# A shifted-window attention block: the values product of two bands in one group, and another order of work on all engines

**Profile.** The page is one execution under the profiler, slowest core; times in us unless marked ns, Lnnn a source line. Parts: engine busy times, 40 slices in busy tenths (PEclk is TensorE's granted clock), DMA queues, the critical chain, the costliest instruction groups (busy, mean ns, idle before and its releaser), DMA issues.

```text
span 3273.7 us, 121784 instructions
## 1 busy us (share of the span) xinstructions
PE 3117.6 (95%) x51984; PEld 2750.4 (84%) x51984; DVE 2814.3 (86%) x7463; ACT 2283.0 (70%) x4478; POOL 1316.7 (40%) x775
## 2 busy tenths in 40 slices
PE   5999999999999999999999999999999999999998
PEld 4888888888888888888888888888888888888887
DVE  6888888888888888888888888888888888888885
ACT  3667766776777677767776777677767776776675
POOL 2344434443444444344434443444344434443442
PEclk9999999999999999999999999999999999999999
DMA  1111111111111111111111111111111111111110
GB/s 51 34 32 37 36 33 32 37 37 32 32 36 37 32 34 35 37 32 36 33 37 32 36 32 37 32 37 32 37 32 37 34 35 32 37 34 34 32 27 22
DMA packets 217584, 111.95 MB, mean 34 GB/s; under 512 B 15094, under 2 KB 216790, under 8 KB 217046
## 3 DMA queue, kind: packets, MB, share of 16 engines
q1 hardware_dynamic: 216899, 104.14, 12.4%
q10 hardware_dynamic: 147, 0.02, 0.0%
HBM read 52.73 MB, written 51.38 MB: 32 GB/s over the span
## 4 chain that ended last, share of the span: by engine, by line
DVE 43%; ACT 30%; PE 16%; issue 10%; SPq 0%; POOL 0%; DMA 0%; DVEq 0%; POOLq 0%; ACTq 0%
DVE stream L620 9%; DVE scores L600 8%; DVE row_max L603 8%; ACT hT L460 7%; DVE xn L588 6%; DVE raw L566 5%; ACT L482 5%; ACT qd L444 4%; PE psum L771 4%; ACT probsT L406 4%; PE psum L729 4%; DVE row_sum L613 4%; PE psum L773 3%; PE psum L772 3%; ACT xT L425 2%
## 5 line engine op out<-in xcount | busy, mean ns | idle before, releaser
L858 PE MATMUL psum<-wfc,hT 128*112 128x128 f32 x7168 | 835.6, 274 | 1.0 <-ACT hT L460 0.7
L858 PEld LDWEIGHTS psum<-wfc,hT 128*112 128x112 f32 x7168 | 797.8, 177 | 8.3 <-ACT hT L460 1.0
L356 POOL TENSOR_TENSOR probs<-probs,row_inv 128x784 f32<-128x784 f32 x256 | 389.4, 1521 | 987.1 <-DVE row_inv L615 987.1
L460 ACT ACTIVATE hT<-psum,bias_h 128x392 f32<-128x392 f32 x1024 | 598.8, 605 | 71.1 <-PE psum L773 70.7
L406 ACT ACTIVATE probsT<-psum 128x512 f32<-128x512 f32 x512 | 281.5, 613 | 484.7 <-PE psum L745 484.7
L588 DVE TENSOR_SCALAR xn<-x_in,mean,rstd 112x128 f32<-112x128 f32 x896 | 466.0, 587 | 1.8 <-POOL rstd L376 1.7
L368 POOL TENSOR_TENSOR stream<-stream,brow_fc 112x896 f32<-112x896 f32 x128 | 267.3, 2088 | 485.6 <-DVE xn L588 485.6
L771 PE MATMUL psum<-x2T_hi,wfc_hi 128*128 128x392 f32 x1024 | 448.7, 438 | 2.6 <-DVE x2T_lo L638 1.5
L400 ACT ACTIVATE probs<-scores 128x784 f32<-128x784 f32 x256 | 224.0, 875 | 210.0 <-DVE scores L605 210.0
L444 ACT ACTIVATE qd<-psum,bias_q,parity_one 128x392 f32<-128x392 f32 x512 | 318.4, 674 | 59.0 <-PE psum L773 55.8
L773 PE MATMUL psum<-x2T_lo,wfc_hi 128*128 128x392 f32 x1024 | 348.5, 340 | 0.0
(11 more groups left out here) (78 smaller groups left out, 5869.6 us busy)
## 6 DMA issues: line engine op xcount, KB each, us to landing
x_in<-in_x SPq DMA_DIRECT2D x224, 168.0 KB
out<-stream SPq DMA_DIRECT2D x224, 168.0 KB
x_in<-in_x SPq DMA_DIRECT2D x224, 17.5 KB
out<-stream SPq DMA_DIRECT2D x224, 17.5 KB
x_in<-in_x SPq DMA_DIRECT2D x224, 10.5 KB
out<-stream SPq DMA_DIRECT2D x224, 10.5 KB
x_in<-in_x SPq DMA_DIRECT2D x32, 96.0 KB
out<-stream SPq DMA_DIRECT2D x32, 96.0 KB
```

What stands on the lines that cost most here:

```text
L356: pool.tensor_tensor(p, p, r.unsqueeze(2).to_broadcast([128, 2 * WINDOWS, N]), ALU.mult).then_inc(probs_normed, 1)
L460: act.activation(hT[:, chunk, band * BAND:(band + 1) * BAND], tok_psum(FC1 + n)[:, 0:BAND], ACT.Gelu, bias=bias_h[:, chunk:chunk + 1]).the ...
L858: last = pe.matmul(tok_psum(FC2 + h)[0:TOK, (t - t0) * C:(t - t0 + 1) * C], hT[:, chunk, t * TOK:(t + 1) * TOK], wfc2[:, chunk, :], start= ...
```

**Timings so far.**

- time, median of 3 (lowest, highest): 3276.84 us (3275.57, 3277.97)
- the profiled execution: 3275.45 us, span 3273.7 us
- PE, PEld busy: 3117.6 us (95%), 2750.4 us (84%)
- DVE busy: 2814.3 us (86%)
- ACT busy: 2283.0 us (70%)
- POOL busy: 1316.7 us (40%)
- the 16 DMA engines: q1, which carries the tokens, 12.4% of their time
- granted clock of TensorE: 0.999 of full speed

**Reference program.**

```python
shortcut = x
h = roll(layer_norm(x, g1, b1), (-3, -3))           # over rows and columns
q, k, v = split(windows(h) @ w_qkv + b_qkv)         # windows: 64 an image, 49 tokens each
attn = (q * 32 ** -0.5) @ k.T + bias + mask         # per head, 49 x 49
attn = softmax(attn)
h = roll(unwindow((attn @ v) @ w_proj + b_proj), (3, 3))
x = shortcut + h
h2 = layer_norm(x, g2, b2)
out = x + gelu(h2 @ w_fc1 + b_fc1) @ w_fc2 + b_fc2  # 512 hidden channels
```

**Patch.**

- The two products of probabilities and values in a round, of 64 matmuls each and each followed by a copy of its own, become one group of 128 matmuls. Its O of both bands lies in the two shared banks (392 columns of each), and one `copy_o` of four ACT instructions, of the same shape as before, empties both banks and signals once at its end.
- Scores of band 1 are made in one part of the round, scores of band 0 (for the next step) about a third of a round apart from it, on the other side of it than before.
- Q and K now both use one of the shared banks, V the other.
- The transposes of the probabilities and their copies take 113 rows and columns (64 + 49) in place of 128.
- Every engine's order of operations is new. The pipeline reaches three steps ahead and two back, so a launch has 133 rounds in place of 132. Semaphores are split by band, half or chunk, and many waits are stated only in the first or last rounds.

Each operation otherwise keeps its shape and its count. The diff, cut to what is spoken of: of `step` only the new orders are shown, for GpSimd, ScalarE, VectorE and TensorE in turn; the old ones are in the listing above.

```diff
+LEAD, LAG = 3, 2
...
+    steps = images * STEPS
+    def has(k):
+        return 0 <= k < steps
+    def upto(k):
+        return min(k, steps - 1) + 1
+    def run_steps(step):
+        for n in range(-LEAD, steps + LAG):
+            step(n)
...
+        V_BANK, Q_BANK, K_BANK = (1, 1), (0, 0), (0, 0)
+        def qkvo_psum(bank):
+            return psum[:, QKVO_BANK + bank, :]
         def o_psum(parity):
-            return psum[:, QKVO_BANK + parity, 0:PAIRS * N]
+            return psum[:, QKVO_BANK + parity, 0:BANDS * PAIRS * N]
         def scores_psum(band):
             return psum[:, S_BANK + 2 * band:S_BANK + 2 * band + 2, 0:BAND]
-        def tok_psum(use):
-            return psum[:, TOK_BANK + use % 2, :]
...
+            def step(n):
+                if has(n - 2):
+                    if n >= steps - 1:
+                        wait(pool, xn2_ready[0], upto(n - 2))
+                    add_row(n - 2, stream, brow_fc2, x1_biased)
+                if has(n - 1):
+                    wait(pool, var2_ready, upto(n - 1))
+                    power(rstd2, ve2, rstd2_ready)
+                if has(n):
+                    wait(pool, inv_ready[0], upto(n))
+                    normalise_probs(0)
+                    wait(pool, inv_ready[1], upto(n))
+                    normalise_probs(1)
+                if has(n + 3):
+                    wait(pool, var1_ready, upto(n + 3))
+                    power(rstd1, ve1, rstd1_ready)
+                if has(n + 2):
+                    wait(pool, x_loaded[(n + 2) % STEPS], dma_count((n + 2) % STEPS, (n + 2) // STEPS))
+                    if has(n - 2):
+                        wait(pool, out_stored[(n + 2) % STEPS], dma_count((n + 2) % STEPS, (n - 2) // STEPS))
+                    if n >= steps - 3:
+                        wait(pool, out_added[1], upto(n - 2))
+                    add_row(n + 2, x_in, brow_proj, x_biased)
+            run_steps(step)
...
+            def copy_probsT(k, band):
+                rows = HALF + N
                 for f in range(2):
-                    wait(act, probsT_made, at.count(4, 2 * band + f + 1))
-                    act.activation(probsT[:, band, f, :, :, :].rearrange("p a q n -> p (a q n)"),
-                                   psum[:, S_BANK + 2 * band + f, :], ACT.Copy).then_inc(probsT_copied, 1)
-            def copy_o(at, band):
-                wait(act, o_made, at.count(2, band + 1))
-                image = oT[:, :, band, :].rearrange("c i (a w j) -> c w a i j", w=2, j=WIN)
+                    wait(act, probsT_made[band], 2 * upto(k - 1) + f + 1)
+                    act.activation(probsT[:, band, f, :, :, :].rearrange("p a q n -> p a (q n)")[:, :, 0:rows],
+                                   psum[:, S_BANK + 2 * band + f, :].rearrange("p (a n) -> p a n", a=PAIRS)[:, :, 0:rows],
+                                   ACT.Copy).then_inc(probsT_copied[band], 1)
+            def copy_o():
                 for parity in range(2):
-                    last = act.activation(image[:, parity, :, :, :],
-                                          o_psum(parity).rearrange("c (a i j) -> c a i j", i=WIN, j=WIN), ACT.Copy)
+                    for band in range(BANDS):
+                        made = o_psum(parity)[:, band * PAIRS * N:(band + 1) * PAIRS * N]
+                        image = oT[:, :, band, :].rearrange("c i (a w j) -> c w a i j", w=2, j=WIN)
+                        last = act.activation(image[:, parity, :, :, :],
+                                              made.rearrange("c (a i j) -> c a i j", i=WIN, j=WIN), ACT.Copy)
                 last.then_inc(o_copied, 1)
-            def copy_x(at, h):
...
+            def step(n):
+                if has(n):
+                    copy_probsT(n, 1)
+                if has(n - 1):
+                    wait(act, fc1_made[0], upto(n - 1))
+                    gelu(0)
+                    wait(act, fc1_made[1], upto(n - 1))
+                    gelu(1)
+                    wait(act, fc1_made[2], upto(n - 1))
+                    gelu(2)
+                if has(n):
+                    wait(act, o_made, upto(n))
+                    copy_o()
+                if has(n - 1):
+                    wait(act, fc1_made[3], upto(n - 1))
+                    gelu(3)
+                    wait(act, fc1_made[6], upto(n - 1))
+                    gelu(6)
+                if has(n + 1):
+                    wait(act, q_made[1], upto(n + 1))
+                    copy_q(1)
+                if has(n - 1):
+                    wait(act, fc1_made[5], upto(n - 1))
+                    gelu(5)
+                if has(n + 1):
+                    wait(act, k_made[1], upto(n + 1))
+                    copy_k(1)
+                if has(n - 1):
+                    wait(act, fc1_made[4], upto(n - 1))
+                    gelu(4)
+                    wait(act, fc1_made[7], upto(n - 1))
+                    gelu(7)
+                if has(n + 2):
+                    wait(act, xT_made[0], upto(n + 2))
+                    copy_x(n + 2, 0)
+                if has(n + 1):
+                    if n < 0:
+                        wait(act, scores_shifted[0], upto(n + 1))
+                    exp(0)
+                if has(n + 2):
+                    wait(act, xT_made[1], upto(n + 2))
+                    copy_x(n + 2, 1)
+                    wait(act, xT_copied[1], upto(n + 2))
+                    round_x(n + 2, 1)
+                if has(n + 1):
+                    wait(act, scores_shifted[1], upto(n + 1))
+                    exp(1)
+                    wait(act, v_made[0], upto(n + 1))
+                    copy_v()
+                    wait(act, gelu_loaded, upto(n))
+                    load_gelu_table()
+                if has(n + 2):
+                    wait(act, k_made[0], upto(n + 2))
+                    copy_k(0)
+                if has(n):
+                    wait(act, x2T_made[0], upto(n))
+                    copy_x2(0)
+                if has(n + 1):
+                    copy_probsT(n + 1, 0)
+                if has(n):
+                    wait(act, x2T_made[1], upto(n))
+                    copy_x2(1)
+                if has(n + 2):
+                    wait(act, q_made[0], upto(n + 2))
+                    copy_q(0)
+            run_steps(step)
...
+            def step(n):
+                if has(n + 1):
+                    if n < 2:
+                        wait(dve, rstd1_ready, upto(n + 1))
+                    if n < 1:
+                        wait(dve, xT_made[1], upto(n))
+                    normalise(xn1, x_in[:, (n + 1) % STEPS, :, :], mean1, rstd1, xn1_ready, 1)
+                if has(n - 2):
+                    wait(dve, x2T_copied[0], upto(n - 2))
+                    split_x2(0)
+                    wait(dve, x2T_copied[1], upto(n - 2))
+                    split_x2(1)
+                if has(n):
+                    if n < 1:
+                        wait(dve, xT_rounded[1], upto(n))
+                    split_x(n, 1)
+                if has(n - 1):
+                    wait(dve, v_made[1], upto(n - 1))
+                    copy_v()
+                if has(n + 1):
+                    normalise(xn1, x_in[:, (n + 1) % STEPS, :, :], mean1, rstd1, xn1_ready, 0)
+                if has(n + 2):
+                    wait(dve, raw1_done, upto(n + 2))
+                    mean_var(raw1, part1, mean1, ve1, raw1_done, parts1_done, stats1_done, var1_ready, upto(n + 2))
+                if has(n):
+                    wait(dve, scores_made[0], upto(n))
+                    if n == 0:
+                        make_bias_rel()
+                    shift_scores(n, 0)
+                if has(n - 1):
+                    wait(dve, proj_made[1], upto(n - 1))
+                    add_to_stream(n - 1, 1, residual_added)
+                    wait(dve, proj_made[0], upto(n - 1))
+                    add_to_stream(n - 1, 0, residual_added)
+                    wait(dve, residual_added[0], upto(n - 1))
+                    stats2(n - 1)
+                    wait(dve, raw2_done, upto(n - 1))
+                    mean_var(raw2, part2, mean2, ve2, raw2_done, parts2_done, stats2_done, var2_ready, upto(n - 1))
+                if has(n):
+                    wait(dve, scores_made[1], upto(n))
+                    shift_scores(n, 1)
+                if has(n - 1):
+                    wait(dve, rstd2_ready, upto(n - 1))
+                    normalise(xn2, stream[:, (n - 1) % STEPS, :, :], mean2, rstd2, xn2_ready, 1)
+                if has(n):
+                    wait(dve, exp_done[0], upto(n))
+                    inverse_sums(n, 0)
+                    wait(dve, exp_done[1], upto(n))
+                    inverse_sums(n, 1)
+                if has(n - 2):
+                    wait(dve, fc2_made[0], upto(n - 2))
+                    if n >= steps + 1:
+                        wait(dve, x1_biased, upto(n - 2))
+                    add_to_stream(n - 2, 0, out_added)
+                if has(n - 1):
```

(183 more changed lines are left out.)

494 lines of the change are left out of this document (121 added, 373 removed).

**Predicted.** TensorE was taken to set the pace, at 25.13 us a round. Less 60 us of waiting, 13 for a tile change and 15 for transposes, plus 8 for a 133rd round, 3277 became 3197 us, between 3125 and 3272.

**Effect.** The kernel now needs 4.2% less time.

The kernel after takes 3139.26 us (3138.33 to 3140.98, 4 runs) against 3277.4 us before on the same chips. The ratio is 0.9578, with a 95% interval of 0.9561 to 0.9594: 4.2% faster, 138 us. The forecast was 3197 us, 80 us faster.

A forecast was written before the change was run, and what follows sets the result against it.

The forecast's parts named there:

- recurring waits removed: TensorE's waits for DVE additions before transposes of x, probability copies before attend, O copy before Q: 120 us, 0.94 a round.
- new wait for the residual addition: Products behind the projection wait for two residual additions in a row; with other new waits, about 60 us saved net.
- TensorE's own work: One change between small and full tiles fewer, 13 us, and transposes of 113 rows and columns, 15 us.
- its three waits: Before transposes of x, attend and Q of band 1: groups idle 54.4, 34.1 and 31.2 us, together 120 us.
- about half of the waiting comes back: New places to wait, at the O copy and behind the projection, leave about half, 60 us, saved net.
- one change between kinds of matmul: Second attend gone, so one change between small and full tiles fewer: 0.1 us a round, 13 us.
- The term for the shorter transposes: Probability transposes with 113 in place of 128 rows and columns: at most 0.19 us a round, counted as 15 us.
- DVE would keep 2 us spare: DVE, busy 22.22 of 25.44 us, would still have about 2 us a round spare, not much for own waits.
- The strongest way to end slower: DVE and PE coupled more tightly: all 0.94 us a round of waiting stays, 0.3 added; about 3295 us.

**Why the prediction was right in direction and too small.**

**Main cause.** The change is faster because the new order of work takes away the waits that recurred in each round, and because in it TensorE's own matmuls follow each other more closely. Cutting short the three operations that those waits ended on, in the kernel before, brought it from 3276.7 to 3122.3 us: that, 154 us, is what the waits were worth. The new order has one wait of its own, which stood for 0.67 us in the rounds that have it. The larger term is the matmuls: the same 406 of a round take 22.88 us in place of 23.90, which is 131 us over the launch. Pauses for the instruction stream give 59 us back. It isn't the joining of attend by itself: with attend split in two again but the new order kept, the kernel took 3144.8 us, against 3139.3 with everything; with attend joined but the old order kept, it took 3415.5 against 3277.7.

The sum of a round, in us, from starts in the timelines:

| | predicted | measured |
|---|---|---|
| recurring waits removed | -0.94 | -1.22 (25.13 to 23.90, with the three operations cut short) |
| new wait for the residual addition | +0.47 | +0.67 in a round without a pause |
| TensorE's own work | -0.22 | -1.02 (23.90 to 22.88) |
| pauses of the instruction stream, and the lower clock behind some | 0 | +0.46 (23.55 to 24.01, mean) |
| sum | -0.69 | -1.11 |

Times 128 rounds, and with 7 us for the longer start and end (8 were predicted), this is -135 us, against -138 measured and -80 predicted. The measured time lies within the range of 3125 to 3272 us, and that owes something to luck: without the pauses, which the prediction didn't have, it would have been some 3080 us, below the range.

**That TensorE sets the pace and its three waits lie on the path** was right, and stronger than said: cutting the waits of the kernel before shortened it by more than their idle time. The step failed in size, since idle time in the rows is counted from the modelled end of a pipelined matmul. 0.81 us of idle time in a round stood for 1.22 us.

**That about half of the waiting comes back** was close for the rounds without a pause, where 0.67 of 1.22 us does. But the wait occurs in 58 of the 128 rounds, so the mean is some 0.3 us a round; that a pause gives DVE time to catch up would explain it, but isn't shown. From the start of the projection to the fc1 product behind it is 2.14 us with the wait of 0.45 us and 1.47 us in a round without it. It is the place that the prediction named, the residual additions behind the projection.

**That TensorE's own work changes by 28 us in all** is the step that failed most. Waits aside, a round's matmuls take 22.88 us (a round of 23.55 less its wait of 0.67) in place of 23.90 (the kernel before with the three operations cut short), which is 131 us over the launch. From start to start in the two orders without their waits (medians over rounds): one attend group in place of two 1.31 against 1.60 us (predicted 0.1 us less); fc2 in one stretch 6.11 against 6.31; the transposes of x and of the normed stream in two stretches 1.41 against 1.66; the eight fc1 products 5.00 against 5.25; projection 1.47 against 1.59; values 1.73 against 1.84; the transposes of the probabilities 1.55 against 1.66. The scores take the same, Q and K 0.30 us more.

The prediction counted one change between kinds of matmul and no other. Counted in the timelines (fc1 and the split products of Q and K as one kind), a round of the old order has 21 changes, of the new one 17. Inside a group the starts lie equally far apart in both, 109 ns in values, fc2 and projection, 180 ns in split products (three matmuls that make up one product); only in the transposes of the probabilities the distance falls from 109 to 97 ns, 0.17 us a round. Nearly all the rest, some 0.85 us, lies at or just behind changes: from the last matmul of attend to a transpose of x it is 253 ns, and the second matmul of a split product starts 280 ns after the first behind another kind. Of this some 0.2 us is a wait in the old order that fell on a weight load, for DVE's split of the normed stream, and that the kernel with three operations cut short still had. The old order also ran 14 separate waits and signals a round on TensorE, the new one none in its steady rounds; with six of them gone from the old order the kernel took 3270.0 us against 3276.3, and the kernel without recurring waits 3116.5 against 3122.3, so those six are worth 0.07 us a round. That the changes and neighbours make up what is left is read from the starts; no run changed the neighbours alone, so it isn't shown by an experiment.

The term for the shorter transposes was right in size: alone in the old order they gave 11 us, predicted 15.

**That DVE would keep 2 us spare** failed. DVE is busy for 23.19 us in a window of 24.20, although its instructions are the same. The subtraction of the row maxima from the scores of band 0 takes 2.54 us where it took 0.97, since GpSimd's addition of the input bias runs as it starts; before, that addition ran beside the normalisation. Over the launch the subtractions grow by 198 us and the normalisations fall by 80. The wait of 0.67 us stands behind this subtraction. That it would go if the subtraction ran free is argued from the timelines only; cutting GpSimd's other addition down left the subtraction at 2.55 us and the time unchanged.

Timeline of DVE, and below it of POOL, of the kernel after:

```profile
1716.55 2.54 DVE L576 TENSOR_TENSOR scores<-scores,row_max 128x784 f32<-128x784 f32 x1
1719.02 1.14 DVE L590 TENSOR_TENSOR stream<-psum,stream 112x384 f32<-112x384 f32 x2
...
1716.15 2.11 POOL L321 TENSOR_TENSOR stream<-x_in,brow_proj 112x896 f32<-112x896 f32 x1
```

**What was not foreseen** is a pause. Attend as one group of 128 small matmuls is 256 instructions in 1.3 us, with 64 matmuls of scores shortly ahead. TensorE then stands still in more than half of the rounds, 77 us in all, without waiting for a semaphore, and goes on 1.2 to 1.7 us after a block of instructions has landed. With one wide product put between the halves of attend the pauses were 19 us; with the wide product between scores and attend taken away they were 116 us and the kernel took 3230.5 us. So the group, with the scores placed shortly ahead of it, gives back some 59 us of what the new order gains.

The strongest way to end slower that the prediction named, that all waits stay and DVE's late work adds 0.3 us a round, did not occur. The run that did end slower, with attend joined in the old order, kept its waits and had 0.75 us a round added (25.88 against 25.13), but by ACT's copies: TensorE waited 101 us for the transposed x, and pauses came on top.

**What to carry to other kernels.**

Where an engine works through a fixed order, first cut short what its recurring waits end on, and time that: it prices those waits, which the idle time of pipelined matmuls understated here (0.81 us idle for 1.22 us). Look at the waits of the weight load too: one of 0.2 us showed only there. Where matmuls of different kinds alternate, count the changes between kinds before an order is chosen; here four fewer in a round went with some 0.85 us less. A product that seems only in the way may be what covers a copy of a PSUM bank; look at both neighbours before it is moved. Joining small matmuls to one group saves changes, but 128 of them with 64 more shortly ahead ran the instruction stream dry: count instructions per microsecond, and look in the trace for idle time that ends on no semaphore and returns at a fixed count of instructions.

**What the runs showed of the hardware.**

- TensorE can run out of instructions at the end of a block of 256. Pauses of up to 2.6 us came where 128 small matmuls had started within 1.2 to 3.0 us (in the kernel after and in three others: attend in two parts, scores next to attend, attend joined in the old order), at one place modulo 256 instructions in the kernel after; in the steady rounds of the kernel before, where 128 in a row take 4.5 us or more, there are none. All 191 pauses of these four kernels end 1.2 to 1.7 us after a packet of 16 KiB on the instruction queue has landed. The Trainium skill, "Runtime: NRT & Kernel Launch", section "Instruction fetch mechanics", says that an engine's instructions are refilled in blocks of 16 KiB, 256 instructions, while the current one runs. The place modulo 256 and the size of the packets agree. The same section holds the fetch to be hidden by the rate of issue; here the measurement decides against that, with 77 us of pauses in the kernel after and 116 in the denser one.
- A second wait on TensorE, an instruction of its own, costs about 10 ns (6 to 8 us for 750 of them).
- After a pause of this kind the granted clock may fall from 2.4 to 1.2 GHz (0.51 in the window of 1094.0 to 1097.5 us, behind a pause of 1.8 us). In the kernel with scores and attend together the mean clock was 0.981, which cost up to 60 us, as an estimate from 123 us at half speed; between the start and the end of that launch, 30 of its 31 stretches at 1.2 GHz begin within 2.3 us of the end of a pause.
- The first starts behind a change between kinds of matmul are late: 253 ns from attend to a transpose, where starts within attend are some 10 ns apart, and 280 ns to the second matmul of a split product, where it is 180 ns behind another such product.
- A DVE subtraction with both inputs in SBUF that starts while GpSimd adds two SBUF tiles takes 2.54 us in place of 0.97, and ends 0.8 us after GpSimd's addition. The Trainium skill, "SBUF — State Buffer", section "Who interferes with whom", has a DVE instruction with two SBUF inputs contend with a GpSimd one that reads SBUF, and calls the shared port pair an exclusive lock. This trace agrees: the subtraction ends about its own undisturbed time after the addition has ended.
